# Graph attention with residual and norm on one core: the context three slots behind the scores in place of four

**Profile.** How to read it: one execution, slowest core, us unless ns; L and a number is a source line. 1 busy time by engine, 2 the same in 40 slices (tenths; PEclk the granted TensorE clock), 3 DMA queues, 4 the chain that set the end, 5 groups by cost and what they waited for, 6 DMA issues and landing times.

```text
span 1139.2 us, 26057 instructions
## 1 busy us (share of the span) xinstructions
PE 1099.6 (97%) x8070; PEld 1095.5 (96%) x8070; DVE 999.4 (88%) x3283; ACT 980.5 (86%) x2885; POOL 848.6 (74%) x1029
## 2 busy tenths in 40 slices
PE   3999999999999999999999999999999999999985
PEld 3899999999999999999999999999999999999975
DVE  6789899899999999989989989989989989989873
ACT  4789898898888889889989989989989889889872
POOL 1477877777777787787787787787787777777772
PEclk9999999999999999999999999999999999999996
DMA  9265555465555455655555555546555546554441
GB/s 204 78 170 167 168 171 167 148 172 169 170 169 169 148 164 169 176 170 161 159 165 167 172 168 155 168 156 176 163 172 163 161 156 179 169 158 152 142 145 50
DMA packets 218267, 182.56 MB, mean 160 GB/s; under 512 B 101776, under 2 KB 201744, under 8 KB 218128
## 3 DMA queue, kind: packets, MB, share of 16 engines
q1 hardware_dynamic: 216784, 180.69, 54.0%
q10 hardware_dynamic: 1344, 0.20, 0.1%
HBM read 105.32 MB, written 75.50 MB: 159 GB/s over the span
## 4 chain that ended last, share of the span: by engine, by line
PE 95%; DVE 2%; ACT 1%; SPq 1%; issue 1%; DMA 0%; POOL 0%; POOLq 0%; DVEq 0%
PE b_ps L569 10%; PE b_ps L571 10%; PE b_ps L570 10%; PE o_ps L569 6%; PE o_ps L571 6%; PE o_ps L570 6%; PE a_ps L570 4%; PE c_ps L571 4%; PE a_ps L569 4%; PE pc_ps L569 4%; PE pc_ps L571 4%; PE c_ps L569 4%; PE sc_ps L571 4%; PE sc_ps L570 4%; PE sc_ps L569 4%; PE a_ps L571 4%
## 5 line engine op out<-in xcount | busy, mean ns | idle before, releaser
L296 POOL TENSOR_TENSOR probs<-probs,prob_inv 128x768 f32<-128x768 f32 x128 | 188.4, 1472 | 190.9 <-DVE prob_inv L520 190.9
L345 ACT ACTIVATE probs<-neg_scores,neg_max 128x128 f32<-128x128 f32 x768 | 301.4, 394 | 14.5 <-DVE neg_max L465 8.5
L275 POOL TENSOR_TENSOR pt_lo<-pt,pt_hi 128x768 fp32r<-128x768 f32 x128 | 235.6, 1841 | 3.1 <-ACT pt_hi L338 3.1
L465 DVE CUSTOM_DVE_ANT_0 neg_scores<-sc_ps,edge_bias 128x128 f32<-128x128 f32 x768 | 179.0, 281 | 5.5 <-PE sc_ps L571 1.2
L374 ACT CAST ctx_hi<-pc_ps 64x384 fp32r<-64x384 f32 x256 | 121.3, 474 | 47.0 <-PE pc_ps L571 40.1
L508 DVE TENSOR_TENSOR ctx_lo<-pc_ps,ctx_hi 64x384 fp32r<-64x384 f32 x256 | 142.1, 555 | 21.0 <-ACT ctx_hi L374 14.9
L259 POOL TENSOR_TENSOR xt_lo<-xt,xt_hi 128x384 fp32r<-128x384 f32 x128 | 130.9, 1023 | 32.1 <-ACT xt_hi L332 22.3
L345 ACT ACTIVATION_READ_ACCUMULATOR probs<-neg_scores,neg_max 128x1 f32 x768 | 144.9, 189 | 0.0
L569 PE MATMUL o_ps<-wf_hi,ctx_hi 128*128 128x384 f32 x384 | 132.1, 344 | 11.9 <-DVE ctx_lo L508 11.9
L571 PE MATMUL o_ps<-wf_lo,ctx_hi 128*128 128x384 f32 x384 | 131.9, 343 | 0.0
L570 PE MATMUL o_ps<-wf_hi,ctx_lo 128*128 128x384 f32 x384 | 131.8, 343 | 0.0
(11 more groups left out here) (98 smaller groups left out, 3956.3 us busy)
## 6 DMA issues: line engine op xcount, KB each, us to landing
moved<-turned SPq DMA_DIRECT2D x128, 384.0 KB, 2.3
pt<-moved SPq DMA_DIRECT2D x512, 96.0 KB, 2.2
x_quad<-in_x_dram SPq DMA_DIRECT2D x128, 192.0 KB, 3.8
x_in<-in_x_dram SPq DMA_DIRECT2D x128, 192.0 KB, 2.6
out_dram<-normed SPq DMA_DIRECT2D x128, 192.0 KB, 2.3
adj_in<-in_adj_dram SPq DMA_DIRECT2D x128, 16.0 KB, 2.3
stage_q<-in_L_gnn_Wq_dram SPq DMA_DIRECT2D x4, 144.0 KB, 3.6
stage_k<-in_L_gnn_Wk_dram SPq DMA_DIRECT2D x4, 144.0 KB, 5.2
```

Source lines behind the costliest of these rows:

```text
L275: nc.gpsimd.tensor_tensor(pt_lo[:, r, :].rearrange("k (h a j) -> k h a j", h=HEADS, a=QUADS), pt[:, at, :].rearrange("k (a h j) -> k h a j ...
L296: nc.gpsimd.tensor_tensor(p, p, r, ALU.mult).then_inc(probs_done, 1)
L345: last = nc.scalar.activation(probs[:, s.half(0), cols], neg_scores[:, cols], ACT.Exp, scale=-1.0, bias=neg_max[:, s.half(0), h:h + 1], ac ...
L465: last = nc.vector.tensor_tensor_reduce(out=neg_scores[:, cols], in0=sc_ps[:, cols], in1=edge_bias[:, s.half(0), :], scale=-1.0, scalar=FL ...
```

**Timings so far.**

| what | before |
|---|---|
| median time | 1140.43 us |
| the profiled execution: its own time, its span | 1140.99 us, 1139.2 us |
| busy share PE, DVE, ACT, POOL | 97%, 88%, 86%, 74% |
| granted clock, mean over the span | 0.991 |
| scores of two graphs in a row start, in the chain | 601.71 us, 610.19 us |
| one matmul in the chain, scores, q, k and context; values and projection | 0.12 us, 0.17 to 0.18 us |
| write `moved` issued, first read `pt` issued, three ordinary slots | 587.62, 590.06; 596.05, 598.37; 613.26, 615.82 us |
| four `pt` reads: issue in all; from issue to landing, median | 1.74 us; 2.2 us |
| start of `pt_hi` in four slots | 602.61, 610.80, 619.57, 627.76 us |
| TensorE waits in all: for the first `xt_lo`; for `ctx_lo` before the projection | 18.4 us; 11.9 us |

**Task.**

```python
q, k, v = heads(x @ Wq + bq), heads(x @ Wk + bk), heads(x @ Wv + bv)
scores = einsum('bhqd,bhkd->bhqk', q, k) / sqrt(64)
probs = softmax(scores + where(adj, 0, -9e15)[:, None], axis=-1)
ctx = einsum('bhqk,bhkd->bhqd', probs, v)
x = layernorm(x + ctx @ Wf + bf)
```

**Modification.** The context, the projection, the residual and the norm run one slot earlier in relation to the scores: `s.before()` is gone, so that slot s has the context of graph s-3. `pt` has two buffers in place of three, `x_bf` four in place of five, v five in place of six. The transposed probabilities are still turned, written and read in the slot after their scores, and `pt_hi` is made in the slot right behind. There is one slot less in all. The loads of `x_quad` are where they were.

```diff
-V_RING = 6
-PT_RING = 3
-BF_RING = 5
+V_RING = 5
-FIRST, LAST = -8, GRAPHS + 6
+FIRST, LAST = -8, GRAPHS + 5
...
 SyncE, slot(s)
-                if s.has(-6):
-                    sp.wait_ge(normed_done, s.at(-5))
-                    sp.dma_start(out[s.at(-6)], normed[:, s.half(0), :]).then_inc(stored[s.half(0)], 16)
+                if s.has(-5):
+                    sp.wait_ge(normed_done, s.at(-4))
+                    sp.dma_start(out[s.at(-5)], normed[:, s.half(1), :]).then_inc(stored[s.half(1)], 16)
                 if s.has(-1):
-                    r, to, old = s.half(1), s.at(-1) % PT_RING, s.at(-3) % PT_RING
+                    r = s.half(1)
                     sp.wait_ge(turned_done, s.at(0))
                     if s.after(3):
-                        sp.wait_ge(pt_loaded[old], s.turn(-3, PT_RING, 64))
+                        sp.wait_ge(pt_loaded[r], s.turn(-3, 2, 64))
                     sp.dma_start(moved[r], turned[:, r]).then_inc(blocks_out[r], 16)
                     sp.wait_ge(blocks_out[r], s.turn(-1, 2))
-                    if s.after(4):
-                        sp.wait_ge(pt_lo_done, s.at(-3))
+                    if s.after(3):
+                        sp.wait_ge(pt_lo_done, s.at(-2))
...
 ScalarE, slot(s)
-                if s.before().has(-2):
-                    pt_high(s.before())
+                if s.has(-2):
+                    pt_high(s)
...
-                if s.before().has(-3):
-                    ctx_high(s.before())
+                if s.has(-3):
+                    ctx_high(s)
...
-                if s.before().has(-4):
-                    norm(s.before())
+                if s.has(-4):
+                    norm(s)
...
 TensorE, slot(s)
-                if s.before().has(-3):
-                    context(s.before())
+                if s.has(-3):
+                    context(s)
...
-                if s.before().has(-3):
-                    projection(s.before())
+                if s.has(-3):
+                    projection(s)
```

More of the change, by code:

```diff
@@ L61, in qk @@
         return -2 <= self.n < GRAPHS - 2
-    def before(self):
-        return Slot(self.n - 1)
     def half(self, d):
@@ L101, in build @@
         xt = sb("xt", [128, 2, CH * TOK])
-        x_bf = sb("x_bf", [TOK, BF_RING, HID])
+        x_bf = sb("x_bf", [TOK, RING, HID])
         adj_in = sb("adj_in", [TOK, RING, TOK], U8)
@@ L122, in build @@
         turned = sb("turned", [TOK, 2, QUADS, HEADS * SIDE])
-        pt = sb("pt", [TOK, PT_RING, QUADS * HEADS * SIDE])
+        pt = sb("pt", [TOK, 2, QUADS * HEADS * SIDE])
         pt_hi = sb("pt_hi", [TOK, 2, HEADS * TOK], F32R)
@@ L160, in build @@
         blocks_out = [sem(f"blocks_out{j}") for j in range(2)]
-        pt_loaded = [sem(f"pt_loaded{j}") for j in range(PT_RING)]
+        pt_loaded = [sem(f"pt_loaded{j}") for j in range(2)]
         scores_done = [sem(f"scores_done{i}") for i in range(2)]
@@ L217, in slot @@
                     sp.dma_start(adj_in[:, s.j, :], adj[s.at(4)]).then_inc(adj_loaded[s.j], 16)
-                if s.has(-6):
-                    sp.wait_ge(normed_done, s.at(-5))
-                    sp.dma_start(out[s.at(-6)], normed[:, s.half(0), :]).then_inc(stored[s.half(0)], 16)
+                if s.has(-5):
+                    sp.wait_ge(normed_done, s.at(-4))
+                    sp.dma_start(out[s.at(-5)], normed[:, s.half(1), :]).then_inc(stored[s.half(1)], 16)
                 if s.has(-1):
-                    r, to, old = s.half(1), s.at(-1) % PT_RING, s.at(-3) % PT_RING
+                    r = s.half(1)
                     sp.wait_ge(turned_done, s.at(0))
                     if s.after(3):
-                        sp.wait_ge(pt_loaded[old], s.turn(-3, PT_RING, 64))
+                        sp.wait_ge(pt_loaded[r], s.turn(-3, 2, 64))
                     sp.dma_start(moved[r], turned[:, r]).then_inc(blocks_out[r], 16)
                     sp.wait_ge(blocks_out[r], s.turn(-1, 2))
-                    if s.after(4):
-                        sp.wait_ge(pt_lo_done, s.at(-3))
+                    if s.after(3):
+                        sp.wait_ge(pt_lo_done, s.at(-2))
                     for b in range(QUADS):
-                        sp.dma_start(pt[SIDE * b:SIDE * (b + 1), to, :].rearrange("i (a n) -> i a n", a=QUADS),
-                                     moved[r, :, b, :].rearrange("(a i) n -> i a n", i=SIDE)).then_inc(pt_loaded[to], 16)
+                        sp.dma_start(pt[SIDE * b:SIDE * (b + 1), r, :].rearrange("i (a n) -> i a n", a=QUADS),
+                                     moved[r, :, b, :].rearrange("(a i) n -> i a n", i=SIDE)).then_inc(pt_loaded[r], 16)
                 group, place = divmod(s.n + 9, LOAD)
@@ L267, in x_and_bias @@
                     pool.wait_ge(out_bias_made, 1)
-                if s.after(BF_RING):
-                    pool.wait_ge(resid_done, s.at(1 - BF_RING))
-                nc.gpsimd.tensor_tensor(x_bf[:, s.n % BF_RING, :], x_in[:, s.j, :], out_bias[:], ALU.add).then_inc(x_bf_done, 1)
+                if s.after(4):
+                    pool.wait_ge(resid_done, s.at(-3))
+                nc.gpsimd.tensor_tensor(x_bf[:, s.j, :], x_in[:, s.j, :], out_bias[:], ALU.add).then_inc(x_bf_done, 1)
             def pt_low(s):
-                r, at = s.half(0), s.at(-2) % PT_RING
+                r = s.half(0)
                 pool.wait_ge(pt_hi_done, s.at(-1))
                 nc.gpsimd.tensor_tensor(pt_lo[:, r, :].rearrange("k (h a j) -> k h a j", h=HEADS, a=QUADS),
-                                        pt[:, at, :].rearrange("k (a h j) -> k h a j", h=HEADS, a=QUADS),
+                                        pt[:, r, :].rearrange("k (a h j) -> k h a j", h=HEADS, a=QUADS),
                                         pt_hi[:, r, :].bitcast(F32).rearrange("k (h a j) -> k h a j", h=HEADS, a=QUADS),
@@ L304, in slot @@
                     x_and_bias(s)
-                if s.before().has(-2):
-                    pt_low(s.before())
-                if s.before().has(-4):
-                    spread(s.before())
+                if s.has(-2):
+                    pt_low(s)
+                if s.has(-4):
+                    spread(s)
                 if s.has(0):
@@ L335, in pt_high @@
             def pt_high(s):
-                r, at = s.half(0), s.at(-2) % PT_RING
-                act.wait_ge(pt_loaded[at], s.turn(-2, PT_RING, 64))
+                r = s.half(0)
+                act.wait_ge(pt_loaded[r], s.turn(-2, 2, 64))
                 nc.scalar.copy(pt_hi[:, r, :].rearrange("k (h a j) -> k h a j", h=HEADS, a=QUADS),
-                               pt[:, at, :].rearrange("k (a h j) -> k h a j", h=HEADS, a=QUADS)).then_inc(pt_hi_done, 1)
+                               pt[:, r, :].rearrange("k (a h j) -> k h a j", h=HEADS, a=QUADS)).then_inc(pt_hi_done, 1)
             def exps(s, p):
@@ L446, in residual @@
                 dve.wait_ge(proj_done, s.at(-3))
-                nc.vector.tensor_tensor(resid[:, s.half(0), :], o_ps[:, 0:HID], x_bf[:, s.at(-4) % BF_RING, :],
+                nc.vector.tensor_tensor(resid[:, s.half(0), :], o_ps[:, 0:HID], x_bf[:, s.j, :],
                                         ALU.add).then_inc(resid_done, 1)
@@ L522, in slot @@
             def slot(s):
-                if s.before().has(-4):
-                    residual(s.before())
+                if s.has(-4):
+                    residual(s)
                 if s.has(5):
@@ L531, in slot @@
                     probs_turned(s)
-                if s.before().has(-4):
-                    statistics(s.before())
+                if s.has(-4):
+                    statistics(s)
                 if s.qk():
                     qk_low(s, 1)
-                if s.before().has(-4):
-                    mean_and_var(s.before())
+                if s.has(-4):
+                    mean_and_var(s)
                 if s.qk():
                     qk_low(s, 0)
-                if s.before().has(-3):
-                    ctx_low(s.before())
+                if s.has(-3):
+                    ctx_low(s)
                 if s.has(0):
```

**After the run.** Change in run time: +2.0%.

The changed kernel took 1162.53 us (median of 4 runs, 1161.74 to 1166.51) against 1140.45 us before, run beside it: a ratio of 1.0201, with a 95% interval of 1.0189 to 1.0213. That is 22.1 us slower. The forecast was 1175 us, with 1146 to 1196 us as its range.

The account below looks back on a forecast made before the run. The prediction took TensorE to bound the body, with gains at the two ends alone: 1140.4 - 4.7 (ends) + 40 (stalls behind bursts) = 1176 us. It predicted 1175 us, range 1146 to 1196 us.

Parts of the forecast that it names:

- TensorE bounds the body, so the change could gain at the ends alone: In four mid-kernel slots of about 8.5 us, PE is busy for all 34.10 us; other engines can only lose time there.
- The write behind the burst lands late and holds pt_hi up: Behind the x_quad burst, reads follow the write by 4.8 us, the last landing near 612.9 us; ScalarE is held 2.1 us.
- The hold costs TensorE 1.3 us a burst, 40 us in all: Late k_lo delays the next scores; after ScalarE absorbs about 0.3 us, PE stalls 1.3 us every fourth slot, 31 bursts.
- Lateness carries over into the next slots at 0.3 us of slack, up to 20 us: If lateness reaches the slot after a burst, the cost is 2 us a burst, some 20 us more in time.
- The two ends gain 4.7 us: A drain slot of 6.65 us goes; context entering the fill a slot earlier takes up to 2.7 us of PE: -4.7 us.
- The rival, 1136 us if ScalarE makes up the lateness: Transfers shift or land sooner, PE never stalls, only the ends count: 1136 us; chance of faster by over 0.2%: 0.13.
- the drain slot of 6.65 us: At the end one drain slot goes, 6.65 us from one copy of the context to the next.

**Why the prediction was right in direction and range, and too high.**

**The main cause.** The change made the kernel 22.1 us slower, from 1140.45 to 1162.53 us, because it took away the one slot of slack that the transposed probabilities had on their way through memory, while every fourth slot still put four loads of x in a row, a burst, ahead of their write in the same queue. With the four loads spread, one to a slot, and all else as changed, the time was 1143.68 us, a ratio to the kernel before of 1.0035 in place of 1.0201, and 18.8 came back of the 22.4 us lost in the body, the 112 slots from the write of graph 8 to that of graph 120 (972.12 us, with the loads spread 953.31 us, before 949.76 us). The same spreading in the kernel before, which has the slack, changed nothing (1140.08 us). Putting the larger buffers back in the changed kernel, with the burst in place, brought nothing that stands clear of the noise either (1161.42 us, a ratio of 1.0184 with an interval that meets that of the changed kernel).

**TensorE bounds the body, so the change could gain at the ends alone.** Right: before, PE was busy for all of 962.00 us between 92 and 1054 us.

**The write behind the burst lands late and holds pt_hi up.** Right as a mechanism. All 27 such writes of the body held ScalarE up before `pt_hi`, for 41.6 us in all. The size was off: the prediction took 2.1 us from a single burst, in which the write took 4.8 us; the mean over 27 bursts of the trace before is 4.00 us (3.02 to 5.08), and the mean hold after is 41.6 / 27 = 1.54 us.

**The hold costs TensorE 1.3 us a burst, 40 us in all.** This is the term that was mis-sized. Spreading took away 41.6 - 4.6 = 37.0 us of hold behind those 27 writes and 18.8 us of the body: 1.4 us of hold and 0.70 us of TensorE for each burst. The absorption was forecast well, 0.8 us a burst (0.5 us before the scores and 0.3 us of idle time) against 0.7 us measured, but on another path: TensorE waited at the projection, for `ctx_lo` (19.8 of the 23.7 us that its weight loads stood idle in the body), and at no scores of the body for `k_lo`. That the two sums agree is therefore in part luck. With 0.7 to 0.8 us absorbed in either case, 0.7 us too much in the hold made the loss nearly twice too large. The prediction also counted 31 bursts; the kernel has 30 between its slots, and 27 of them have their write in the body. In all the burst term was 21 us too high (40 us against 18.8), and the forecast missed by 12.5 us only because two errors went the other way: the gain of 4.7 us at the ends that did not come, and 3.5 us of loss in the body that it did not name.

**Lateness carries over into the next slots at 0.3 us of slack, up to 20 us.** Wrong as a cost of the burst: of the 27 slots right behind one whose `pt_hi` was held, none had a wait for `pt`. There is a second, smaller loss that the prediction did not name: with the loads spread, cut in two or left out altogether, the body still took 2.9 to 3.6 us more than before (952.71 to 953.31 against 949.76 us). There ScalarE waits for `pt`, mostly in stretches around 170 to 380 us and 740 to 930 us, behind writes that take up to 4.4 us, or behind reads whose issue takes 1.7 to 2.6 us from the first to the last in place of 1.3, with no burst of four ahead of them. The trace of before has such writes too (7 of the 85 outside the bursts took over 2.9 us to the first read), and nothing waited for them.

The traces show what stands beside these late transfers. About every 17 us, once in two slots, queue 8 moves 16 KB of the kind "instruction" (65 transfers, 1.06 MB in the span). In the kernel without the loads, 10 writes of the body had such a transfer start between 0.1 us before and 2.0 us after their issue, and they took 2.70 to 4.06 us to the first read; the other 102 took 2.32 to 2.72 us. In the kernel before, the 7 late writes are the very 7 of the 85 with such a transfer. Where it starts 2.2 to 3.5 us after the write, it is the issue of the reads that is drawn out (1.72 to 2.53 us in the kernel without the loads, 1.49 us at most elsewhere). Together, 11.9 of the 12.9 us that `pt_hi` waited in the body without the loads, and 12.7 of 12.9 us with the loads spread, lie at graphs where such a transfer starts between 0.2 us before the write and 3.5 us behind it. These lines are of the kernel without the loads, graph 92 (822.3 to 824.5 us) and graph 91 before it (813.8 to 816 us), where queue 8 has no line:

```profile
q8 instruction: 1, 0.02, 3.3%
...
moved<-turned SPq DMA_DIRECT2D x1, 384.0 KB, 3.8
```

```profile
moved<-turned SPq DMA_DIRECT2D x1, 384.0 KB, 2.3
```

No run moved these transfers, so that they make the writes late is likely but not shown.

**The two ends gain 4.7 us.** Wrong: they cancel. The drain, behind the body, gained 4.25 us, the fill, ahead of it, lost 4.19 us. In both the slots are shorter than in the body, so that the reads come later in terms of slots, and nothing fills the wait. In the fill ScalarE is held at the first `pt_hi` for 2.11 us and TensorE then for 2.23 us, beside the 2.7 us of context and projection that moved there; a wait of 0.79 us for `k_lo` that TensorE had in the kernel before at 58.73 us is gone, and 2.7 + 2.23 - 0.79 = 4.1 us is near the 4.19 us. The bursts are not the cause: without any loads the fill is as long, 108.22 us against 108.41. In the drain the last three `pt_hi` wait 1.70, 0.60 and 3.23 us. The row of the last one, in the timeline of ACT after:

```profile
1143.24 0.83 ACT L332 CAST pt_hi<-pt 128x768 fp32r<-128x768 f32 x1 [3.23 <-DMA pt<-moved]
```

So the drain slot of 6.65 us that was to go brought 4.25 us, and the fill cost 4.19 us where at most 2.7 us had been forecast.

**The rival, 1136 us if ScalarE makes up the lateness.** It did not come true: even with no burst of four the kernel took 1143.5 to 1144.3 us. The lost slot, with the fewer buffers that went with it, costs 2.9 to 3.8 us by itself, so the change had no gain to give in any order of the loads that was tried.

**What to carry to other kernels.**

A stage taken out of a software pipeline gains at most at the two ends, and only if every step in between fits its new distance in the worst slot, not in the median one. Take the slack of each transfer from all slots of the trace, bursts included: here three slots of four fitted with 0.3 to 0.7 us to spare and the fourth did not, and that one set the price. When a burst of loads shares a queue with a transfer that somebody waits for, cut it to what the slack can hide; here two loads in a row cost hardly more than one at a time (1144.3 against 1143.68 us), four made it 1162.53 us.

**What the runs showed of the hardware.**

The delay of a write behind loads in the same queue did not grow in proportion to their number: behind four loads of 192 KB in a row the write took 4.14 us to the first read that it releases, behind two 2.53 and 2.58 us, behind one or none 2.35 us (medians). Some writes took 2.9 to 4.6 us without such loads right ahead of them, in clusters: in the changed kernel with the loads spread at graphs 29 to 39 and 92 to 104, without loads at graphs 29 to 35 and 92 to 98, in the kernel before at graphs 49 to 57 and 112 to 122. Of the 42 such writes over 2.9 us in these four kernels 37 have a 16 KB transfer of the kind "instruction" on queue 8 that starts within 2 us of their issue. Behind a burst it comes on top: in the changed kernel the 11 such writes with one took 4.45 us on average, the 16 without 3.67 us.
